# Q ring of four with maxima sent into their row by transfers, and pass one in pairs

## The edit

- Q^T has one ring of four places (`QTs`) in which pass one and pass two read the same data, where before it had two rings of two; the second transpose T2 and its copy by ScalarE are gone.
- VectorE writes the negated maxima to a tile of their own (`negm`). The sync engine's queue waits for them, stores them to `md` in DRAM as 128 x 8 single values of 4 bytes, transposed, waits for that, and loads two rows of 2 KB into row 48 of each head's half of Q^T. It does so once a unit behind the store of the unit's result, and waits for the last rows ahead of the output stage's loads.
- Pass one runs in pairs of matmuls, one pair in each of the eight steps of a unit, between `scores` and `weighted`; before, four matmuls stood in every second step behind `weighted`. A reduction now takes 512 scores of both heads in place of 1024 of one.
- VectorE inverts the denominators behind the fifth reduction of a unit and normalises behind the seventh; before, both stood behind the fourth.
- The stretch at the end of the experts in which the first two units' pass one is interleaved (`TAIL`) has 14 tiles in place of 16. The denominators' matmuls are as before.

```diff
@@ -29,7 +29,7 @@
 ROWS = NF * P
 RING = 4
 LATE = 4
-TAIL = 16
+TAIL = 14
 ST = 64
 MCOL = 48
 PAIRS = NH // 2
@@ -72,6 +72,7 @@
         qd = nc.dram_tensor("qd", ((GROUPS + 1) * 2 * L, P), F32, kind="Internal").ap()
         kd = nc.dram_tensor("kd", ((GROUPS // 2 + 1) * L, 2 * ST), F32, kind="Internal").ap()
         vd = nc.dram_tensor("vd", ((GROUPS // 2 + 1) * L, 2 * DV), F32, kind="Internal").ap()
+        md = nc.dram_tensor("md", (2, 2 * QT, P), F32, kind="Internal").ap()
         cd = nc.dram_tensor("cd", ((UNITS + 1) * P, QH), F32, kind="Internal").ap()
@@ -113,8 +114,6 @@
         KT_raw, KT4 = sb_both("KT", [P, 2, 2, L])
         KT = KT4[:, 0, :, :]
         QT_raw, QTs = sb_both("QT", [P, 4, QH])
-        QT1 = QTs[:, 0:2, :]
-        QT2 = QTs[:, 2:4, :]
         base_gu_w = KT4[:, :, :, :].rearrange("p a b c -> p (a b c)")
         base_dn_w = QTs[:, :, :].rearrange("p a c -> p (a c)")
@@ -151,6 +150,7 @@
         table = sb("table", [P, 1])
         rstd = sb("rstd", [P, NT])
         mpart = sb("mpart", [P, 2, QT * 2 * 2])
+        negm = sb("negm", [P, 2, 2, QT])
         den_t = xT[:, :, :].rearrange("p r c -> p (r c)")
         rden_t = sb("rden_t", [P, QH // 32])
@@ -211,6 +211,8 @@
         t_k, t_v = sem("t_k_loaded"), [sem(f"t_v_loaded{i}") for i in range(2)]
         t_misc, t_miscev = sem("t_misc_in_psum"), sem("t_misc_evacuated")
         t_p1, t_red, t_negm = sem("t_pass1_in_psum"), sem("t_pass1_reduced"), sem("t_negmax_ready")
+        t_ms = [sem(f"t_negmax_stored{i}") for i in range(2)]
+        t_mx = [sem(f"t_negmax_in_row{i}") for i in range(2)]
         t_s, t_e, t_pv = sem("t_scores_in_psum"), sem("t_exp_done"), sem("t_pv_done")
         t_add, t_cev = sem("t_probs_added"), sem("t_ctx_evacuated")
         t_dt, t_rd, t_rb, t_nrm = sem("t_den_transposed"), sem("t_den_inverted"), sem("t_rden_spread"), sem("t_ctx_normalised")
@@ -228,13 +230,13 @@
-        PRO = [(-3, "T1"), (-3, "K0"), (-3, "K1"), (-2, "T1"), (-1, "T1"), (-1, "T2")]
-
-        SLOT = {"K0": 0, "K1": 0, "T1": 1, "DEN": 3, "T2": 5}
+        PRO = [(-3, "T1"), (-3, "K0"), (-3, "K1"), (-2, "T1"), (-1, "T1")]
+
+        SLOT = {"K0": 0, "K1": 0, "T1": 1, "DEN": 3}
         BODY = []
         for lu in range(8):
             k = {0: ["K0"], 1: ["K1"]}.get(lu % 4, [])
-            BODY += [(lu, n) for n in sorted(["T1", "T2", "DEN"] + k, key=lambda n: SLOT[n])]
+            BODY += [(lu, n) for n in sorted(["T1", "DEN"] + k, key=lambda n: SLOT[n])]
         def misc_index(it, lu, name):
@@ -248,7 +250,7 @@
                 return {-2: 4, -1: 5}[lu]
             if lu == 0:
                 return it * len(BODY) + len(PRO)
-            return misc_index(it, lu - 1, "T2") + 1
+            return misc_index(it, lu - 1, "T1") + 1
         def misc_of(lu, slot):
             return [n for l, n in BODY if l == lu and SLOT[n] == slot]
@@ -377,10 +379,25 @@
             load_x(NF - 1, (NF - 1) % 2)
             sp.wait_ge(t_misc, 3)
             load_k(0, 1)
+
+            def send_max(it, lu):
+
+                v = lu + 2
+                sp.wait_ge(t_negm, at(it, v, 1, 1))
+                sp.dma_start(md[v % 2].rearrange("c p -> p c"), negm[:, v % 2, :, :].rearrange("p e t -> p (e t)"),
+                             allow_slow_non_contiguous=True).then_inc(t_ms[v % 2], 16)
+                sp.wait_ge(t_ms[v % 2], 16 * (v // 2 + 1) if it is None else it * 64 + 16 * (v // 2 + 1))
+                for e in range(2):
+                    row = e * ST + MCOL
+                    sp.dma_start(QTs[row:row + 1, v % 4, :].bitcast(F32),
+                                 md[v % 2, e * QT:(e + 1) * QT, :].rearrange("(o t) p -> o (t p)", o=1)).then_inc(t_mx[v % 2], 16)
+
+            send_max(None, -2)
             for n in (NF - 4, NF - 3, NF - 2, NF - 1):
                 store_y(n, n % 2)
             for h in range(2):
                 sp.wait_ge(f_ys[h], YS_ALL[h])
+            send_max(None, -1)
             sp.dma_start(wo, w_out.rearrange("(c p) d -> p c d", p=P)).then_inc(o_w, 16)
             with sp.Fori(0, UNITS // 8) as it:
                 for lu in range(8):
@@ -395,11 +412,14 @@
                         load_k(it, lu // 4 + 2)
                     sp.wait_ge(t_nrm, at(it, lu, 1, 3))
                     sp.dma_start(cd[ds(at(it, lu, 1) * P, P), :], ctx_nrm[:, lu % 2, :]).then_inc(t_cst[lu % 2], 16)
+                    send_max(it, lu)
                 for j in range(4):
                     sp.wait_ge(o_y[j], it * 32 + 32)
                 sp.dma_start(y_pick_rows[:, ds(it * (8 * D), 8 * D)], y_stage).then_inc(o_pick, 16)
+            for h in range(2):
+                sp.wait_ge(t_mx[h], 32 * (UNITS // 2 + 1))
             xo = x.rearrange("b (t p) d -> (b t) p d", p=P)
             def load_ctx(t):
                 b, tb = divmod(t, TB)
@@ -667,9 +687,7 @@
                 act.wait_ge(t_misc, misc_index(it, lu, name) + 1)
                 if name == "T1":
-                    dst = QT1[:, (lu + 3) % 2, :]
-                elif name == "T2":
-                    dst = QT2[:, (lu + 1) % 2, :]
+                    dst = QTs[:, (lu + 3) % 4, :]
                 else:
                     g2 = 0 if lu < 0 else (lu // 4 + 1) % 2
                     k = int(name[1])
@@ -941,11 +959,12 @@
                     ev_y(n - 1, (n0 + h - 1) % 2)
-            def reduce(it, lu, qt, e):
-
-                dve.wait_ge(t_p1, at(it, lu + 2, 16, 4 * qt + 3 + e))
-                V.tensor_reduce(mpart[:, lu % 2, 4 * qt + 2 * e:4 * qt + 2 * e + 2],
-                                ps_f[e][:, :].rearrange("p (c k) -> p c k", c=2), AX.X, ALU.max).then_inc(t_red, 2)
+            def reduce(it, lu, kt):
+
+                dve.wait_ge(t_p1, at(it, lu + 2, 16, 2 * kt + 2))
+                qt, kc = kt // 2, kt % 2
+                V.tensor_reduce(mpart[:, lu % 2, 4 * qt:4 * qt + 4].rearrange("p (e k) -> p e k", k=2)[:, :, kc],
+                                ps_f[kc][:, :].rearrange("p (e k) -> p e k", e=2), AX.X, ALU.max).then_inc(t_red, 2)
             def reduce_one(lu, j):
@@ -954,7 +973,9 @@
             def negmax(it, lu):
                 dve.wait_ge(t_red, at(it, lu + 2, 16, 16))
-                V.tensor_reduce(q_nat[:, (lu + 2) % 4, :, :].rearrange("p t (e c) -> p t e c", e=2)[:, :, :, MCOL].bitcast(F32R),
+                if it is not None:
+                    dve.wait_ge(t_mx[lu % 2], it * 128 + 32 * (lu // 2 + 1))
+                V.tensor_reduce(negm[:, lu % 2, :, :].rearrange("p e t -> p t e").bitcast(F32R),
                                 mpart[:, lu % 2, :].rearrange("p (t e k) -> p t e k", e=2, k=2),
                                 AX.X, ALU.max, negate=True).then_inc(t_negm, 1)
@@ -1002,14 +1023,12 @@
             dve.wait_ge(t_set, 3)
             with dve.Fori(0, UNITS // 8) as it:
                 for lu in range(8):
-                    for qt in range(2):
-                        reduce(it, lu, qt, 0)
-                        reduce(it, lu, qt, 1)
-                    invert(it, lu)
-                    normalise(it, lu)
-                    for qt in range(2, 4):
-                        reduce(it, lu, qt, 0)
-                        reduce(it, lu, qt, 1)
+                    for kt in range(8):
+                        reduce(it, lu, kt)
+                        if kt == 4:
+                            invert(it, lu)
+                        if kt == 6:
+                            normalise(it, lu)
                     negmax(it, lu)
@@ -1201,11 +1220,6 @@
                     pe.wait_ge(t_q[v % 4], cnt)
                     for j in range(QT):
                         last = tr(ps_misc[:, j * P:(j + 1) * P], q_nat[:, v % 4, j, :], ident)
-                elif name == "T2":
-                    v = lu + 1
-                    pe.wait_ge(t_negm, at(it, v, 1, 1))
-                    for j in range(QT):
-                        last = tr(ps_misc[:, j * P:(j + 1) * P], q_nat[:, v % 4, j, :], ident)
                 elif name == "DEN":
                     pe.wait_ge(t_add, at(it, lu, 6, 6))
                     for a in range(2):
@@ -1224,29 +1238,28 @@
                 qt, e, kc = j // 4, j // 2 % 2, j % 2
                 if j == 0:
                     pe.wait_ge(t_miscev, before_unit(None, lu))
-                mm(ps_misc, QT1[e * ST:(e + 1) * ST, lu % 2, qt * P:(qt + 1) * P],
+                mm(ps_misc, QTs[e * ST:(e + 1) * ST, (lu + 2) % 4, qt * P:(qt + 1) * P],
                    KT[e * ST:(e + 1) * ST, (lu + 2) // 4 % 2, kc * 512:(kc + 1) * 512], start=True, stop=True).then_inc(t_p1, 1)
-            def fill_all(it, lu, qt):
-
-                if qt == 0:
+            def fill_pair(it, lu, kt):
+
+                if kt == 0:
                     pe.wait_ge(t_miscev, before_unit(it, lu))
                 g2 = (lu + 2) // 4 % 2
-                for kc in range(2):
-                    for e in range(2):
-                        if kc == 0:
```

(15 more changed lines are left out.)

## The program it belongs to

```python
xn = layernorm(x)                                   # x: 2 x 1024 x 256
q, k = rope(q), rope(k)                             # 16 values a head
scores = einsum('bkgqd,bkld->bkgql', qg, k) / 4     # 1024 keys for each query
probs = softmax(scores)                             # the largest score is taken off first
ctx = einsum('bkgql,bkle->bkgqe', probs, v)         # 64 values a head
x = x + ctx.reshape(...) @ W_out + b_out + ffn(xn)
```

## The kernel as it stood

| what | value |
|---|---|
| time, median of 3 runs (lowest to highest) | 1060.66 us (1059.94 to 1063.91) |
| profiled execution's own time, and its span | 1059.72 us, 1057.8 us |
| TensorE matmuls, busy | 952.7 us (90%) |
| VectorE | 700.5 us (66%) |
| GpSimd | 672.0 us (64%) |
| ScalarE | 454.9 us (43%) |
| mean TensorE clock granted, of full speed | 0.968 |
| chain that ended last, largest shares | TensorE 66%, VectorE 10%, issue 7%, DMA 7% |

### Its profile

One profiled execution on the slowest core, in us unless ns is written; L12 is line 12 of the kernel. 1 busy time (PEld: TensorE's weight loads), 2 busy tenths in 40 slices (PEclk: granted clock), 3 DMA queues, 4 the chain that ended last, 5 costly groups with the idle time before them and its releaser, 6 DMA issues.

```text
span 1057.8 us, 17367 instructions
## 1 busy us (share of the span) xinstructions
PE 952.7 (90%) x4894; PEld 526.4 (50%) x4895; DVE 700.5 (66%) x986; ACT 454.9 (43%) x650; POOL 672.0 (64%) x372
## 2 busy tenths in 40 slices
PE   4775697999989999999999999999999999998776
PEld 3554586778877777333333333333333333332666
DVE  5848764455536665576766676766767676777887
ACT  2541122222223222556555565656565555655221
POOL 2539168134530001688988898989889898988643
PEclk9988899899989999999999999999999999999888
DMA  6898435133351112321203110222112221114665
GB/s 213 227 270 287 150 130 184 55 109 109 121 155 43 40 41 55 90 71 36 70 27 100 45 60 30 64 87 58 49 35 69 76 64 30 60 46 118 184 189 155
DMA packets 140912, 105.82 MB, mean 100 GB/s; under 512 B 36672, under 2 KB 130880, under 8 KB 140352
## 3 DMA queue, kind: packets, MB, share of 16 engines
q1 hardware_dynamic: 124768, 75.52, 24.6%
q10 hardware_dynamic: 11360, 15.08, 4.2%
q0 software_dynamic: 4736, 14.68, 4.2%
HBM read 57.28 MB, written 41.94 MB: 94 GB/s over the span
## 4 chain that ended last, share of the span: by engine, by line
PE 66%; DVE 10%; issue 7%; DMA 7%; POOL 4%; ACT 3%; SPq 2%; ACTq 0%; POOLq 0%; DVEq 0%
PE ps L1256 21%; PE ps_s L1248 8%; PE ps_f L1239 8%; PE ps L1133 7%; PE ps_f L1112 6%; PE ps L1213 5%; POOL xd L486 3%; ACT big L704 3%; PE ps_s L1112 3%; DMA wrk<-yd 2%; PE ps L1208 2%; PE ps L1203 2%; DMA xt_in<-xd 2%; DMA kd<-wrk 2%; PE ps_f L1119 2%
## 5 line engine op out<-in xcount | busy, mean ns | idle before, releaser
L947 DVE TENSOR_REDUCE mpart<-ps_f 128x2 f32<-128x1024 f32 x256 | 301.8, 1219 | 143.0 <-PE ps_f L1239 121.6
L704 ACT ACTIVATE big<-ps_s 128x1024 f32<-128x1024 f32 x256 | 262.2, 1024 | 188.5 <-PE ps_s L1248 188.3
L529 POOL TENSOR_TENSOR big<-big 128x1024 f32<-128x1024 f32 x128 | 299.1, 2376 | 0.6
L1256 PE MATMUL ps<-big,mid 128*64 128x512 f32 x1032 | 278.3, 618 | 0.8 <-DVE wrk L813 0.6
L539 POOL TENSOR_TENSOR big<-big 128x1024 f32<-128x1024 f32 x64 | 151.2, 2363 | 64.0 <-ACT big L704 64.0
L1248 PE MATMUL ps_s<-QT_r,KT_r 64*128 64x512 f32 x512 | 117.2, 449 | 8.1 <-ACT big L704 8.1
L1239 PE MATMUL ps_f<-KT_r,QT_r 64*128 64x512 f32 x512 | 95.8, 445 | 2.9 <-DVE mpart L947 2.9
L1239 PEld LDWEIGHTS ps_f<-KT_r,QT_r 64*128 64x128 f32 x512 | 39.1, 184 | 107.7 <-DVE mpart L947 69.5
L1256 PEld LDWEIGHTS ps<-big,mid 128*64 128x64 f32 x1032 | 51.0, 134 | 77.6 <-issue 75.8
L1248 PEld LDWEIGHTS ps_s<-QT_r,KT_r 64*128 64x128 f32 x512 | 49.0, 184 | 80.3 <-issue 75.5
L1112 PE MATMUL ps_f<-big_r,xT_hi 128*128 x232 | 76.8, 412 | 0.0
(11 more groups left out here) (161 smaller groups left out, 1426.8 us busy)
## 6 DMA issues: line engine op xcount, KB each, us to landing
mid<-qd SPq DMA_DIRECT2D x36, 256.0 KB, 2.9
cd<-big SPq DMA_DIRECT2D x33, 256.0 KB, 2.1
qd<-wrk SPq DMA_DIRECT2D x16, 512.0 KB, 3.3
big<-cd SPq DMA_DIRECT2D x16, 512.0 KB, 5.7
yd<-wrk SPq DMA_DIRECT2D x55, 128.0 KB, 1.7
mid<-kd SPq DMA_DIRECT2D x20, 256.0 KB, 4.0
xt_in<-xd SPq DMA_DIRECT2D x39, 128.0 KB, 2.1
big<-L_ffn_expert_gate_up ACTq DMA_DIRECT2D x4, 1024.0 KB, 8.6
```

The costliest lines, as they stand in the source:

```text
L529: nc.gpsimd.tensor_tensor(o, o, probs[:, kt, :, :], ALU.add).then_inc(t_add, 1)
L704: nc.scalar.activation(probs[:, kt, :, :], ps_s[:, :].rearrange("p (h q) -> p h q", h=2), ACT.Exp, scale=SCALE).then_inc(t_e, 1)
L947: V.tensor_reduce(mpart[:, lu % 2, 4 * qt + 2 * e:4 * qt + 2 * e + 2], ps_f[e][:, :].rearrange("p (c k) -> p c k", c=2), AX.X, ALU.max).th ...
L1256: last = mm(ps_ctx[e * DV:(e + 1) * DV, :], v_nat[:, g2, kt, :], probs[:, kt, e, :], start=start, stop=stop)
```

## Timing with the edit

Change in run time: +2.0%.

The changed kernel takes 1083.04 us (median of 4 runs, 1081.06 to 1083.64) against 1061.22 us; the ratio is 1.0199, with a 95% interval of 1.0175 to 1.0223. It is slower by about 22 us, above the forecast range of 1049 to 1078 us, and the profiled execution's span rose from 1057.8 to 1081.5 us, by 23.7 us.

| stretch | before, us | after, us | difference |
|---|---|---|---|
| start of the span to the first maxima in the loop | 443.44 | 442.07 | -1.4 |
| 28 of the 31 intervals in the loop | 478.79 | 458.18 | -20.6 |
| the 3 intervals behind an iteration's first maxima | 52.21 | 82.72 | +30.5 |
| last maxima to the end | 83.36 | 98.53 | +15.2 |

The account below looks back on a forecast made before the run. In the attention loop no engine alone was taken as the bound: TensorE and ScalarE hand `ps_s` back and forth. From 1060.7 us, minus 10 gained, plus 9 at the end and 3 at boundaries: about 1063 us, range 1049 to 1078.

Parts of the forecast that it names:

- the store's duration: Sync queue, each unit: storing the maxima in 1024 pieces was taken to land in 4.0 us, like a load of K.
- The three boundaries: Loop's inner boundaries: gathered rows' transfer slips some 9 us, GpSimd's slack takes most, leaving 1 us lost each, 3 in all.
- forecast round trip of 8 us: Sync queue: storing the maxima to DRAM plus two row loads needs about 8 us, hidden by the unit between.
- The end: Output stage: its loads, queued behind the last maxima, store, rows and a wait, come about 12 us later; 9 reach the end.
- The gain: Attention loop: removed transpose, paired matmuls and slower denominators' step together gain 0.3 us a unit, 10 us over 32 units.
- the transpose's 0.66 us a unit: Attention loop: removing the second transpose T2 saves up to 0.66 us of TensorE a unit.
- The named way to be slower: Maxima store: 4-byte pieces take 10 us, not 4; end and three boundaries each lose 6 us more, about 1087 us.

## Review

### Why the prediction was wrong

The measured outcome has one main cause: the store of the maxima in 1024 pieces of 4 bytes, which holds the sync queue for 8 to 12 us in each unit, with the transfers behind it. That cost 30.5 us at the loop's three inner boundaries and 15.2 us at the end, against 20.6 us that the other units gained. With the same order and the same 4 KB in 128 runs of 32 bytes (the maxima then arrive in permuted places) the kernel took 1041.53 us in place of 1083.04, and was 1.8% faster than the kernel before instead of 2.0% slower.

- **The step that failed: the store's duration.** The prediction gave it 4.0 us because a load of K has as many pieces and lands in that. It took 9.4 us. That load's pieces have 256 bytes, and they go from DRAM into the chip's memory; these have 4, go out to DRAM, and those of one partition lie 512 bytes apart there. The number of pieces is thus no measure of time by itself. At one boundary, where the store took 10.5 us, its packets were through 2 us behind its issue and kept the 16 DMA engines busy for 5% of the time; in the other 8 us the queue waited for the store to be reported complete. Whether the size, the scatter or the number of pieces makes it is open; the run with 128 runs changed all three.
- The Trainium skill, "DMA: Bandwidth & Descriptors", section "Specifications", gives 512 bytes or more as the least transfer for full rate, and says that below this the DMA engine does a read-modify-write. The pieces of both stores are under that, and the stores took 9.4 and 1.4 us, so the rule alone doesn't tell them apart.
- **The three boundaries: mechanism right, size wrong.** The prediction had the transfer of gathered rows slip by some 9 us at the loop's boundaries, and GpSimd's slack take all but 1 us. It slipped by 16.3 us, from 4.7 us ahead of the unit's maxima to 11.7 us behind them; the 9 us come near the forecast round trip of 8 us alone and leave out the 4.7 us that the transfer had in hand. GpSimd waited 15 us and the unit behind lost over 10 us: 30.5 us in three, where 3 were forecast. GpSimd has about 15 us of work in a unit of 16, so it can't make good a wait of that size. Behind the stall, with TensorE busy for only 1.55 of 6 us, its granted clock was 1.2 of 2.4 GHz, and the denominators' matmuls took 3.68 in place of 1.89 us. With the store in 128 runs the slip was about 8 us, near the 9 that were assumed: GpSimd waited 6.8 us, and the three units behind the boundaries lasted 1.0 to 1.3 us longer than the same unit of the first iteration, which has no such wait. So the 1 us fits the slip that the prediction assumed; the slip was wrong.
- **The end: mechanism right, size wrong.** The output stage's loads were to come 12 us later against the last maxima, with 9 us of that reaching the end. They came 16.5 us later (from 3.7 us ahead to 12.7 us behind), and the end lost 15.2 us. With the store in 128 runs it lost 6.8 us, and 12.4 us of the 15.2 went away when the two sends for units that are never computed were left out.
- **The gain: too small by half.** 10 us were forecast over the loop, for the second transpose, the pairs and a slower step with the denominators together. The intervals other than the three behind the boundaries gained 20.6 us. The prediction gave no split, but named the transpose's 0.66 us a unit first. Putting pass one back in fours, with VectorE's order of before, cost 17.4 us, and without the pairs a unit was only 0.06 us shorter than in the kernel before. In fours, TensorE's step with four matmuls lasted 2.0 us, and at the end of a step with none it waited 0.2 us for ScalarE; with two in every step, the steps without transposes or denominators last 1.69 to 1.77 us and that wait is gone. The step with the denominators grew from 3.06 to 3.39 us.
- **The named way to be slower was the one that came.** The prediction's sentence on 4-byte pieces that take 10 us, with the end and three boundaries losing by it, gave 1087 us; the store took 9.4 us and the kernel 1083.04. That the two are so close is in part luck: its end was right (15 us, measured 15.2), but its boundaries were 9 us too small (21 against 30.5) and its gain 11 us too small, and the two errors cancel. It should have been priced as the likely case, for no row of the kernel before showed a store of such pieces.
- **One thing isn't settled.** With the gathered rows moved ahead of the store, GpSimd's waits fell from 15 us to between 7 and 8, but that kernel took 1056.69 us and not 1049. With the sends for units that are never computed left out too it took 1053.51 and not 1037, and there VectorE came back from the loop's end up to 8.2 us late (2.9 us in the kernel before). The rows' 1 MB and the store's pieces shared the DMA engines in the first 3 us of that wait, but the engines were almost idle in its last 5 us. That VectorE was waiting for instructions is argued from the times of the instruction packets, and no run tried it.

### What to carry to other kernels

A transfer's time can't be taken from another with the same number of pieces: look for one with the same size of piece and the same direction, and if the trace has none, price the slow case. When a transfer with a wait behind it enters a queue that works in order, list everything that stands behind it in that queue, count each one's slip from where it stood before, and ask who waits for it, at the loop's boundaries and at the end above all; a hidden round trip can still delay its neighbours. Work that fits into the gaps of a tight exchange between two engines is better spread in equal parts over all of them than put in every second one.

### What the runs showed that was not expected

A store of 4 KB in 4-byte pieces took 9.4 us, and in 32-byte runs 1.4 us. At the boundary that was looked at, the 4-byte pieces' packets were through in 2 us, and the landing came 8.5 us behind them. A 1 MB copy that shared the engines with such a store landed in 11.1 us in place of 5.8, though the store moves 4 KB. And with pieces and rows moving together, VectorE's return at the loop's boundary took 6.0 to 8.2 us in one kernel and 3.4 to 4.0 in another, where it is 2.8 to 3.2 otherwise.
